# Reordering the vector engine's work in a gated feed-forward stage, and splitting a final normalisation between two engines

## The diff under test

On DVE a step of the gated stage was: normalise two batches ahead, statistics three ahead, gated product one ahead, addition. It becomes: gated product one ahead, normalise three ahead, addition, statistics four ahead. The normalisation of batch 2 and the statistics of batch 3 move into the stage's lead-in, and POOL's order follows. For batches 0 to 4 of the last normalisation the step (x - mean) * rstd leaves DVE: POOL also makes shift = -mean * rstd (two small operations and two drains), and ACT computes x * rstd + shift, one activation for each tile. Batches 5 to 7 stay on DVE, now behind all statistics.

```diff
+        f_shift = sb("f_shift", [P, TILES])
...
                     inverse_root(f_rstd[:, here], f_st2[:, here, 1]).then_inc(f_rstd_ready, 1)
+                    if b < BATCH - 3:
+                        pool.drain()
+                        G.tensor_tensor(f_shift[:, here], f_st2[:, here, 0], f_rstd[:, here],
+                                        ALU.mult)
+                        pool.drain()
+                        G.tensor_scalar(f_shift[:, here], f_shift[:, here], -1.0, None,
+                                        ALU.mult).then_inc(f_shift_ready, 1)
...
                 def f_added(b):
                     here = slice(b * UPS, (b + 1) * UPS)
-                    pool.wait_ge(f_normed, b + 1)
+                    if b < BATCH - 3:
+                        pool.wait_ge(f_scaled_sb, b + 1)
+                    else:
+                        pool.wait_ge(f_normed, b - (BATCH - 3) + 1)
...
                 biased(m1 + 1)
+                biased(m1 + 2)
+                rstds(m1 + 3)
                 for b in range(BATCH - 2):
                     if b < BATCH - 3:
-                        rstds(m1 + b + 3)
-                    biased(m1 + b + 2)
+                        biased(m1 + b + 3)
+                    if b < BATCH - 4:
+                        rstds(m1 + b + 4)
...
+                def f_scaled(b):
+                    act.wait_ge(f_shift_ready, b + 1)
+                    for i in range(b * UPS, (b + 1) * UPS):
+                        last = nc.scalar.activation(f_y[:, i], xc[:, i], ACT.Identity, bias=f_shift[:, i:i + 1],
+                                                    scale=f_rstd[:, i:i + 1])
+                    last.then_inc(f_scaled_sb, 1)
...
                 for b in range(BATCH - 3):
                     c_step(m1 + b, 3)
+                    if l == DEPTH - 1 and b >= 3:
+                        f_scaled(b - 3)
                 for b in range(BATCH - 3, BATCH):
                     c_step(m1 + b, BATCH - 1 - b)
+                    if l == DEPTH - 1:
+                        f_scaled(b - 3)
...
                 def c_step(m, b, ahead):
-                    if ahead >= 2:
-                        c_normalised(m + 2)
-                    if ahead >= 3:
-                        c_stats(m + 3)
                     if ahead >= 1:
                         c_gated(m + 1)
+                    if ahead >= 3:
+                        c_normalised(m + 3)
                     dve.wait_ge(w2_ps, m + 1)
                     c_added(m, b)
+                    if ahead >= 4:
+                        c_stats(m + 4)
...
                 c_gated(m1)
+                c_normalised(m1 + 2)
                 b_added(TILES - 1)
+                c_stats(m1 + 3)
                 for b in range(BATCH):
-                    c_step(m1 + b, b, min(3, BATCH - 1 - b))
-                    if l == DEPTH - 1:
-                        if b >= 1:
-                            f_stats(b - 1)
-                        if b >= 3:
-                            f_normalised(b - 3)
+                    c_step(m1 + b, b, min(4, BATCH - 1 - b))
+                    if l == DEPTH - 1 and b >= 1:
+                        f_stats(b - 1)
```

More of the change, by code:

```diff
@@ L309, in build @@
         f_rstd_ready = sem("f_rstd_ready")
+        f_shift_ready = sem("f_shift_ready")
         f_normed = sem("f_normed")
+        f_scaled_sb = sem("f_scaled_sb")
         f_ready = sem("f_ready")
```

## The computation

```python
def _layer(x, wqkv, qs, ksc, wo, lg, lb, w1, b1, w2, b2):
    ...
    x = x + o @ wo
    h = shift_token(x)
    mu = h.mean(-1, keepdims=True)
    var = h.var(-1, keepdims=True)
    h = (h - mu) / jnp.sqrt(var + 1e-05) * lg + lb
    h = h @ w1 + b1
    a, g = jnp.split(h, 2, axis=-1)
    h = a * jax.nn.gelu(g, approximate=False)
    x = x + h @ w2 + b2
    return x
...
x = x + _layernorm(_L0_ffn_ref(_layernorm(x, axis=-1), ...), axis=-1)
```

## The kernel as it stood

| | us |
|---|---|
| median of 3 runs | 544.45 (544.08 to 544.88) |
| the profiled execution | 543.99 |
| its span | 542.2 |
| PE busy | 500.0 (92%) |
| DVE busy | 448.9 (83%) |
| ACT busy | 333.2 (61%) |
| POOL busy | 251.5 (46%) |

### Profiler output for the unedited kernel

The page is one execution under the profiler, slowest core; times in us unless marked ns, Lnnn a source line. Parts: engine busy times, 40 slices in busy tenths (PEclk is TensorE's granted clock), DMA queues, the critical chain, the costliest instruction groups (busy, mean ns, idle before and its releaser), DMA issues.

```text
span 542.2 us, 13793 instructions
## 1 busy us (share of the span) xinstructions
PE 500.0 (92%) x5324; PEld 356.9 (66%) x5324; DVE 448.9 (83%) x945; ACT 333.2 (61%) x765; POOL 251.5 (46%) x222
## 2 busy tenths in 40 slices
PE   8799999999984799999999999968999999999983
PEld 3356666666652467777777789836677776778873
DVE  6667778978677999999999866489999999986766
ACT  4355545455542588788887754348788887876330
POOL 4587697769234244243342333143342442432455
PEclk9799999999997899999999999989999999999998
DMA  5400000000000011121121210001121321220002
GB/s 169 131 1 2 2 2 1 3 1 2 1 1 1 20 42 41 25 47 31 39 45 26 47 64 24 1 20 42 22 45 25 89 44 25 47 44 11 3 17 62
DMA packets 21837, 17.19 MB, mean 32 GB/s; under 512 B 9698, under 2 KB 17292, under 8 KB 21772
## 3 DMA queue, kind: packets, MB, share of 16 engines
q1 hardware_dynamic: 21772, 16.31, 12.4%
HBM read 5.69 MB, written 1.05 MB: 12 GB/s over the span
## 4 chain that ended last, share of the span: by engine, by line
PE 47%; issue 19%; POOLq 17%; POOL 8%; DVE 6%; ACT 2%; DMA 1%; SPq 0%; DVEq 0%
POOLq L465 15%; PE wide L1418 10%; PE bank L1528 5%; PE wide L1507 5%; PE wide L1477 4%; PE wide L1444 4%; PE bank L1418 4%; PE wide L1563 4%; PE bank L1518 2%; PE wide L1495 2%; PE bank L1495 2%; POOLq L459 2%; PE wide L1573 2%; POOL rstd L460 2%; PE wide L1463 2%
## 5 line engine op out<-in xcount | busy, mean ns | idle before, releaser
L464 POOL TENSOR_TENSOR b_rn<-b_ss,power 128x16 f32<-128x16 f32 x32 | 94.1, 2941 | 157.0 <-DVE b_ss L1061 156.9
L464 POOL TENSOR_TENSOR a_rn<-a_ss,power 128x64 f32<-128x64 f32 x7 | 73.9, 10552 | 20.7 <-DVE a_ss L880 20.7
L1418 PE MATMUL wide<-b_wqkv,hT 128*128 128x512 f32 x128 | 70.6, 643 | 9.8 <-DVE b_ra L812 9.1
L721 ACT ACTIVATE b_p<-wide,b_mx 128x128 f32<-128x128 f32 x256 | 69.3, 389 | 5.7 <-DVE b_mx L1084 5.7
L617 ACT ACTIVATE a_exp<-wide,feat_bias 128x1024 f32<-128x1024 f32 x32 | 35.6, 1113 | 29.8 <-PE wide L1267 29.6
L1290 PE MATMUL wide<-a_f 64*128 64x128 f32 x768 | 52.6, 285 | 0.0
L1290 PEld LDWEIGHTS wide<-a_f 64*128 64x128 f32 x768 | 46.7, 192 | 6.7 <-issue 5.5
L1061 DVE TENSOR_REDUCE b_ss<-b_sq 128x16 f32<-128x1024 f32 x32 | 39.0, 1218 | 12.4 <-ACT b_sq L696 12.4
L1563 PE MATMUL wide<-c_hT,c_w 128*128 128x256 f32 x192 | 46.4, 379 | 0.0
L1507 PEld LDWEIGHTS wide<-b_vb,b_pT 128*64 128x64 f32 x512 | 32.4, 137 | 20.7 <-issue 17.7
L812 DVE TENSOR_TENSOR a_S<-wide,causal 128x1024 f32<-128x1024 f32 x32 | 39.1, 1222 | 8.3 <-PE wide L1290 7.9
(11 more groups left out here) (158 smaller groups left out, 1136.8 us busy)
## 6 DMA issues: line engine op xcount, KB each, us to landing
b_vb<-b_v SPq DMA_DIRECT2D x64, 130.0 KB, 2.4
b_wqkv<-L_ffn_wqkv SPq DMA_DIRECT2D x2, 768.0 KB, 5.1
result<-xn SPq DMA_DIRECT2D x8, 128.0 KB, 1.8
xs<-xs SPq DMA_DIRECT2D x32, 31.8 KB
c_w<-L_ffn_w SPq DMA_DIRECT2D x4, 170.5 KB
x<-L_attn_x SPq DMA_DIRECT2D x1, 512.0 KB, 5.8
b_wo<-L_ffn_wo SPq DMA_DIRECT2D x2, 256.0 KB, 6.1
x<-L_attn_x SPq DMA_DIRECT2D x2, 128.0 KB, 2.3
```

The lines of the kernel that those rows point to most:

```text
L464: G.tensor_tensor(out, x, power[:, 0:1].broadcast_to(list(out.shape)), ALU.pow)
L721: last = nc.scalar.activation(b_p[:, h], wide[2][:, h * KEYS:(h + 1) * KEYS], ACT.Exp, bias=b_mx[:, h:h + 1], scale=-1.0)
L1418: return T.matmul(out, hT[:, i // UPS % 2, at:at + P], b_wqkv[:, a * INNER:(a + 1) * INNER], start=True, stop=True)
```

## Timing with the edit

Run time went down by 0.72%.

The changed kernel takes 540.13 us (median of 6 runs, 539.33 to 541.35) against 544.84 us of the kernel before (6 runs, the three first ones among them). The ratio is 0.9928 with a 95% interval of 0.9908 to 0.9947, so it is faster by 0.5% to 0.9%, or 3.9 us.

The account below looks back on a forecast made before the run. With the scaling off DVE, PE was to set the pace at 4.15 us a batch in the second layer's gated stage. The sum was 544.45 - 3.6 - 0.1, or 540.8 us, with a range of 540.0 to 542.2.

Parts of the forecast that it names:

- PE needs 4.15 us a batch and lost 3.60 us over four batches: Second layer's gated stage: PE, unheld, needs 4.15 us a batch; four batches took 20.20 us, 3.60 us more than that.
- c_hn is made a whole step earlier, so the wait goes: Second layer's gated stage: c_hn comes a whole step earlier, removing PE's 0.93 us wait before its transpose.
- The first layer gains next to nothing: First layer's gated stage: it has no last-normalisation work on DVE, so it should gain next to nothing.
- DVE keeps up because the scaling left it: Second layer's gated stage: without the scaling DVE's 4.35 us a batch becomes about 3.8, below PE's 4.15.
- ACT pays 0.7 us and POOL 0.6 us a batch, with a few tenths of slack ahead of the gelu: Moved scaling costs ACT perhaps 0.7 us, POOL some 0.6 a batch; ACT's shift wait has few tenths' slack before gelu.
- The strongest way to end slower, a ring through the shift, the scaling and the next gelu: Late POOL shift delays ACT's gelu, gated product, statistics and next shift over five batches: about 546 us; chance slower 0.04.
- The tail moves as a whole: Tail: POOL, released by batch 5's statistics, runs back to back to the span's end 9.0 us later; all moves earlier.
- The sum, 540.8 us: Whole kernel: 544.45 less 3.6 in the second layer's gated stage and at most 0.1 in the lead-in.

## Review

### Why the prediction was right, and where steps of it were off

The main cause of the gain of 3.9 us: on DVE, which works through its queue in program order, the last normalisation's statistics and scaling stood ahead of the normalisation into c_hn that PE needed next. PE waited for it in each of four batches of the second layer, 0.42 to 0.93 us by the profile. The new order puts c_hn ahead of that work and of the addition, and it is ready 0.65 us before PE needs it; PE then took 4.15 us for each batch and waited for no engine. With the order alone and the scaling left on DVE the kernel took 540.27 us beside 540.04 us for the full change and 544.08 us for the kernel before.

- **PE needs 4.15 us a batch and lost 3.60 us over four batches.** Right. After the change PE took 16.61 us for these four batches instead of 20.20, 3.59 us less. With the last normalisation moved behind the loop and everything else old, it took 16.60 us. The wait of 0.93 us for c_hn that the prediction names held in two of the four batches; in the other two it was 0.42 us. The same gap, batch after batch, on the engine that should be full can, by the Trainium skill ("Perfetto Trace Analysis", section "Optimization Strategy"), mean too few buffers. Here the trace speaks against that cause, since the same single buffer for c_hn gives 4.15 us as soon as the work ahead of it in DVE's queue goes.
- **c_hn is made a whole step earlier, so the wait goes.** The wait went, but c_hn did not come a whole step earlier. It has a single buffer, which PE frees only at the transpose of the batch ahead, and in its step it now stands behind the gated product. In the fullest batch it starts 0.05 us behind the start of PE's gate product instead of 1.74 us, so 1.69 us earlier and not 4.15. That was enough: the longest wait was 0.93 us. In a kernel where c_hn really stood 3.66 us ahead of its transpose, PE's pace was the same 4.15 us.
- **The first layer gains next to nothing.** Right: 24.98 us instead of 25.07 over six batches.
- **DVE keeps up because the scaling left it.** The conclusion was right, the reason not needed. DVE works 3.65 us for a batch after the change (I had 3.8). With the scaling kept on DVE only one step holds every kind of work; DVE had no idle time in it, but was no later than PE, and PE kept its 4.15 us. The prediction took the work of the one fullest step, 4.35 us, for every batch and did not look how many batches hold all of it. Moving the scaling alone, in the old order, took only 0.62 us out of the four batches.
- **ACT pays 0.7 us and POOL 0.6 us a batch, with a few tenths of slack ahead of the gelu.** Both terms were too small. The two activations took 0.88 us; the shift came 0.86 us after the root's end (515.46 to 516.32, two operations with 0.16 us of issue before each). The Trainium skill, "ScalarE: Activation LUTs", section "What ACT_TABLE_LOAD costs", puts a ScalarE activation of N elements with immediates at 186 ns + 0.833 N, 93 ns more for each per-partition operand, and has neighbours overlap by 93 ns; as an estimate from that page two such activations with scale and bias per partition make 0.86 us, and the trace agrees with 0.88. The slack ahead of the gelu was used up: in two batches ACT waited 1.71 us for the shift, and the next gelu started as the scaling ended, 0.20 us behind its gate product, as it does without a scaling.
- **The strongest way to end slower, a ring through the shift, the scaling and the next gelu.** It did not close: PE waited for nobody. Nor could it have run over five batches, since only three of the five scalings have a gelu behind them in ACT's queue. Behind the gelu 1.0 us was left: ACT's affine step ended at 518.80 and PE's gate product that reads it started at 519.80. So, as an estimate from these two rows, a shift up to about 1.0 us later would not have reached PE through that step; no run moved the shift. With the scaling on DVE this risk is not there at all, and the time is the same.
- **The tail moves as a whole.** Right: 14.35 us from the last gate product to the end, 14.36 before. One reading in it was loose: POOL does not work to the end of the span, its last addition ends 2.3 us ahead of it in both kernels.
- **The sum, 540.8 us.** Measured 540.13 and, in later runs, 540.04. The gain of 3.9 us by the ratio was forecast as 3.7; by the medians alone it is 4.7. The profiles put the rest into the lead-ins (0.15 us together with the first layer's stage, for which I had 0.1) and into 0.15 us ahead of anything changed, which is run to run: in two profiles of the changed kernel the first layer's first gate product starts at 315.04 and at 314.38.

### What to carry to other kernels

When an engine that is idle for 0.96 us of a batch's 4.8 or 5.3 holds up a full one, look at what stands ahead of the needed instruction in its queue before taking work off it; here moving the needed instruction ahead of the other work brought everything, and the move to another engine nothing that could be measured. With a single buffer, "one batch further ahead" in the program is not a batch of time: look where in the step the instruction stands and when its buffer comes free. When a lead is lengthened, put first in the step what the full engine waits for soonest: the normalisation three ahead and the statistics, placed ahead of the gated product, made PE late by 0.36 to 0.38 us once in each layer. And count how many steps hold every kind of work before taking the fullest one for all.

### What the hardware showed that I had not expected

DVE and POOL slow each other down in this stage. DVE's normalisation of two tiles from SBUF to SBUF takes 0.57 to 0.60 us with no large POOL operation beside it. In the kernel with the scaling alone moved to ACT it took 0.99 us when POOL added two tiles of 128x128 meanwhile. At the end of the changed kernel, beside two such additions, two tiles took 1.42 us:

```profile
533.70 1.40 POOL L574 TENSOR_TENSOR xn<-xn,x 128x256 f32<-128x256 f32 x2
533.77 1.42 DVE L854 TENSOR_SCALAR xn<-xs,f_st,f_rstd 128x128 f32<-128x128 f32 x2 [0.70 <-POOL f_rstd L463]
```

POOL's small shift operation likewise took 0.35 us when it began inside DVE's normalisation (515.97), and 0.22 us later in the kernel. DVE's statistics were not slowed: four operations took 0.60 us beside POOL's addition (512.38, changed kernel) and 0.60 us with POOL idle (504.54, kernel before). The Trainium skill, "SBUF — State Buffer", section "SBUF: two separate sides", has VectorE in a two-port mode and GpSimd share a pair of ports under an exclusive lock, so that the one that comes second waits for the whole instruction. The trace agrees for DVE's second tile beside POOL's addition at 523.04: it took 0.76 us instead of 0.31 to 0.34 and ended 0.09 us behind the addition, while the first tile, begun ahead of it, took 0.31. No run here took the contention away by itself, so its mechanism stays argued. It cost PE 0.42 us in the kernel with the scaling alone, and nothing in the changed kernel, where no large POOL operation ran beside c_hn in the loop.
